# Six expert mixtures transposed by the DMA in 16-bit halves in place of TensorE

## The diff under test

For batches 0 to 5 the transpose leaves TensorE. GpSimd parts the float32 mixture into its low and high 16-bit halves (`part_halves`), one DMA of the SP queue transposes both (`turn_halves`), GpSimd joins them into float32 again (`join_halves`), ScalarE makes the high part from that tile, and GpSimd, in place of VectorE, makes the low part (`mix_low` of GpSimd). Buffers are two deep. Batches 6 and 7 stay as they were. The high parts of batches 0 and 1 move behind the second choice of experts, and the calls of `project` and `finish` stand elsewhere among the blocks. The waits of `project` and `finish` on each other are unchanged.

```diff
         ow_lo = ow_lo_t[:, :].rearrange("p (c n) -> p c n", c=C)
         ow = ow_t[:, :].rearrange("p (c n) -> p c n", c=C)
+        halves = [zq_t[:, C * P * i:C * P * (i + 1)].bitcast(U16) for i in range(2, 6)]
+        joined = [zq_t[:, C * P * i:C * P * (i + 1)] for i in range(6, 8)]
         last_mixT = zq_t[:, 0:C * P]
         last_term = zq_t[:, C * P:(C + 1) * P]
...
             sp.dma_start(raw[P - 1:P, e % RAW, 1, :], expert_b[e:e + 1, :]).then_inc(bias_in[e], 16)
+        def result(sp, b):
+            sp.wait_ge(y_ready, b + 1)
+            sp.dma_start(by_channel(out, b), xv[:, b, :]).then_inc(results_out, 16)
+        def turn_halves(sp, b):
+            sp.wait_ge(halves_parted, b + 1)
+            if b >= 2:
+                sp.wait_ge(halves_joined, b - 1)
+            sp.dma_start_transpose(halves[2 + b % 2].rearrange("p (k n) -> p k n", n=P),
+                                   halves[b % 2]).then_inc(halves_turned[b % 2], 16)
         @block.sync
...
                     raw_bias(sp, e - 1)
             raw_bias(sp, E - 1)
-            for b in range(B - 1):
-                sp.wait_ge(y_ready, b + 1)
-                sp.dma_start(by_channel(out, b), xv[:, b, :]).then_inc(results_out, 16)
+            for b in range(BG + 1):
+                turn_halves(sp, b)
+            result(sp, 0)
+            result(sp, 1)
+            turn_halves(sp, BG + 1)
+            for b in range(2, B - 1):
+                result(sp, b)
             sp.wait_ge(y_ready, B + 1)
             sp.dma_start(by_channel(out, B - 1), xv[:, B - 1, :]).then_inc(results_out, 16)
...
                 pool.tensor_tensor(xv[:, b, :], xv[:, b, :], obias[:, :], ALU.add).then_inc(bias_added, 1)
+            def part_halves(b):
+                pool.wait_ge(mixed_in, added(b, EP - 1))
+                if b >= 2:
+                    pool.wait_ge(halves_turned[b % 2], 16 * (b // 2))
+                pool.tensor_copy(halves[b % 2].rearrange("p (k f) -> p k f", k=2),
+                                 mix[:, b % BG, :].bitcast(U16).rearrange("p (f k) -> p k f", k=2)).then_inc(halves_parted, 1)
+            def join_halves(b):
+                pool.wait_ge(halves_turned[b % 2], 16 * (b // 2 + 1))
+                if b >= 2:
+                    pool.wait_ge(mixture_high_ready, b - 1)
+                pool.tensor_copy(joined[b % 2].bitcast(U16).rearrange("p (f k) -> p k f", k=2),
+                                 halves[2 + b % 2].rearrange("p (k f) -> p k f", k=2)).then_inc(halves_joined, 1)
+            def mix_low(b):
+                pool.wait_ge(mixture_high_ready, b + 1)
+                pool.tensor_tensor(mixT_lo[:, b % 2], joined[b % 2], mixT_hi[:, b % 2].bitcast(F32),
+                                   ALU.subtract).then_inc(pool_mixture_low_ready, 1)
             pool.memset(kpad[:, L:L + P], 0.0).then_inc(constants_ready, 1)
...
             for n in range(2, 8):
                 add_bias(n)
+            part_halves(0)
+            part_halves(1)
+            for b in range(BY_DMA):
+                join_halves(b)
+                mix_low(b)
+                if b + 2 < BY_DMA:
+                    part_halves(b + 2)
         @block.scalar
...
             def mixed(b):
-                act.wait_ge(mixture_transposed, b + 1)
+                if b < BY_DMA:
+                    act.wait_ge(halves_joined, b + 1)
+                else:
+                    act.wait_ge(mixture_transposed, b + 1 - BY_DMA)
                 if b >= 2:
                     act.wait_ge(projected, b - 1)
-                act.activation(mixT_hi[:, b % 2], obank[:, 0:C * P], ACT.Copy).then_inc(mixture_high_ready, 1)
+                turned = joined[b % 2] if b < BY_DMA else obank[:, 0:C * P]
+                act.activation(mixT_hi[:, b % 2], turned, ACT.Copy).then_inc(mixture_high_ready, 1)
             for c in range(C):
...
             activate(13)
             activate(14)
-            mixed(0)
             z_high(6)
             z_high(7)
             activate(15)
             activate(16)
-            mixed(1)
             route(1)
             activate(17)
             route_gates(1)
+            mixed(0)
             activate(18)
             activate(19)
+            mixed(1)
+            activate(20)
+            activate(21)
             mixed(2)
-            for n in range(20, 24):
-                activate(n)
+            activate(22)
+            activate(23)
             mixed(3)
-            for n in range(24, 27):
-                activate(n)
+            activate(24)
+            activate(25)
+            activate(26)
             mixed(4)
             activate(27)
...
             for c, turned in enumerate((obank, red[1])):
-                act.wait_ge(mixture_transposed, B + c)
+                act.wait_ge(mixture_transposed, B + c - BY_DMA)
                 act.activation(last_mixT[:, P * c:P * (c + 1)], turned[:, 0:P], ACT.Copy).then_inc(mixture_high_ready, 1)
...
                 pe.wait_ge(mixed_in, added(b, EP - 1))
-                if b:
-                    pe.wait_ge(mixture_low_ready, b)
-                else:
-                    pe.wait_ge(act_queries_evacuated, 2 * (LOADS - 1))
                 for c in range(C):
                     last = pe.transpose(obank[:, P * c:P * (c + 1)], mix[:, b % BG, P * c:P * (c + 1)], ident[:, :])
...
                 own = mix[:, (B - 1) % BG, :]
-                pe.wait_ge(mixture_low_ready, B - 1)
+                pe.wait_ge(mixture_low_ready, B - 1 - BY_DMA)
                 pe.wait_ge(mixed_in, 2 * len(BLOCKS))
                 pe.transpose(obank[:, 0:P], own[:, 0:P], ident[:, :]).then_inc(mixture_transposed, 1)
...
                 if b:
                     pe.wait_ge(y_ready, b)
-                pe.wait_ge(mixture_low_ready, b + 1)
+                if b < BY_DMA:
+                    pe.wait_ge(pool_mixture_low_ready, b + 1)
+                else:
+                    pe.wait_ge(mixture_low_ready, b + 1 - BY_DMA)
                 for c in range(C):
                     hi, lo = mixT_hi[:, b % 2, P * c:P * (c + 1)], mixT_lo[:, b % 2, P * c:P * (c + 1)]
...
             experts(13, *BLOCKS[13])
             experts(14, *BLOCKS[14])
-            mix_transposed(0)
             z_transposed(6)
             z_transposed(7)
             experts(15, *BLOCKS[15])
             experts(16, *BLOCKS[16])
-            mix_transposed(1)
             route_logits(1)
             experts(17, *BLOCKS[17])
...
             experts(18, *BLOCKS[18])
             experts(19, *BLOCKS[19])
-            mix_transposed(2)
             project(0)
             experts(20, *BLOCKS[20])
...
             experts(22, *BLOCKS[22])
             experts(23, *BLOCKS[23])
-            mix_transposed(3)
             project(2)
-            for n in range(24, 27):
-                experts(n, *BLOCKS[n])
+            experts(24, *BLOCKS[24])
             project(3)
-            mix_transposed(4)
+            experts(25, *BLOCKS[25])
+            experts(26, *BLOCKS[26])
             experts(27, *BLOCKS[27])
+            project(4)
             experts(28, *BLOCKS[28])
-            mix_transposed(5)
-            project(4)
             experts(29, *BLOCKS[29])
-            experts(30, *BLOCKS[30])
             project(5)
             mix_transposed(6)
+            experts(30, *BLOCKS[30])
             experts(31, *BLOCKS[31])
             project(6)
...
                 if k == 0 and b >= BG:
-                    dve.wait_ge(mixture_transposed, b - BG + 1)
+                    dve.wait_ge(halves_parted, b - BG + 1)
                 acc = mix[:, b % BG, :]
                 first, second = [gates[:, b, 2 * k + e:2 * k + e + 1] for e in range(2)]
...
             accumulate(13, *BLOCKS[13])
             accumulate(14, *BLOCKS[14])
-            mix_low(0)
             z_low(6)
             z_low(7)
             accumulate(15, *BLOCKS[15])
-            mix_low(1)
             choose_values(1)
             choose_experts(1)
...
             accumulate(16, *BLOCKS[16])
             accumulate(17, *BLOCKS[17])
+            accumulate(18, *BLOCKS[18])
+            accumulate(19, *BLOCKS[19])
+            accumulate(20, *BLOCKS[20])
             finish(0)
-            mix_low(2)
-            for n in range(18, 21):
-                accumulate(n, *BLOCKS[n])
+            accumulate(21, *BLOCKS[21])
+            accumulate(22, *BLOCKS[22])
             finish(1)
-            for n in range(21, 24):
-                accumulate(n, *BLOCKS[n])
+            accumulate(23, *BLOCKS[23])
+            accumulate(24, *BLOCKS[24])
             finish(2)
-            mix_low(3)
-            for n in range(24, 27):
-                accumulate(n, *BLOCKS[n])
+            accumulate(25, *BLOCKS[25])
+            accumulate(26, *BLOCKS[26])
             finish(3)
-            mix_low(4)
             accumulate(27, *BLOCKS[27])
             accumulate(28, *BLOCKS[28])
             finish(4)
-            mix_low(5)
             accumulate(29, *BLOCKS[29])
```

(8 more changed lines are left out.)

## The program it belongs to

```
x = x + tanh(g_xattn) * conv_attention(ctx, ctx, layernorm(x))      # long convolution, 16 heads of 8
z = layernorm(x)
probs = softmax(z @ router_w + router_b);  p, i = top_k(probs, 2);  p = p / sum(p)
gates = sum_k p[k] * onehot(i[k])                                  # 8 experts
expert_out[e] = gelu(z @ expert_w[e] + expert_b[e])
mixture = sum_e gates[e] * expert_out[e]                           # 128 rows x 256 of each of 8 batches
x = x + tanh(g_ffn) * (mixture @ out_w + out_b)
```

## The kernel as it stood

| | |
|---|---|
| Time, median of 3 | 110.54 us (110.53 to 110.79) |
| The profiled execution: time | 110.7 us |
| The profiled execution: span | 108.9 us |
| TensorE (PE) busy | 102.8 us, 94% |
| VectorE (DVE) busy | 86.3 us, 79% |
| ScalarE (ACT) busy | 58.7 us, 54% |
| GpSimd (POOL) busy | 54.1 us, 50% |
| Chain that ended last | PE 83%, DMA 12%, DVE 1% |
| Mean granted TensorE clock | 0.992 |

### One profiled run, no edit

One profiled execution on the slowest core, in us unless ns is written; L12 is line 12 of the kernel. 1 busy time (PEld: TensorE's weight loads), 2 busy tenths in 40 slices (PEclk: granted clock), 3 DMA queues, 4 the chain that ended last, 5 costly groups with the idle time before them and its releaser, 6 DMA issues.

```text
span 108.9 us, 1951 instructions
## 1 busy us (share of the span) xinstructions
PE 102.8 (94%) x592; PEld 87.5 (80%) x592; DVE 86.3 (79%) x295; ACT 58.7 (54%) x149; POOL 54.1 (50%) x79
## 2 busy tenths in 40 slices
PE   3996999999999999999999999999999999999970
PEld 3994778788989988867898888887778888888950
DVE  0177699999998799999799996987389986867850
ACT  4063759475354548754599579855363344352520
POOL 3004998899999999920999799600000000000000
PEclk9999999999999999999999999999999999999996
DMA  2956999638847433011000000000000111011022
GB/s 75 291 173 155 276 369 328 192 95 196 278 143 225 156 121 100 0 44 53 6 3 0 0 0 0 0 0 0 0 0 8 46 48 48 0 51 26 23 75 75
DMA packets 10956, 10.02 MB, mean 92 GB/s; under 512 B 1306, under 2 KB 10946, under 8 KB 10946
## 3 DMA queue, kind: packets, MB, share of 16 engines
q1 hardware_dynamic: 9570, 8.85, 27.4%
q10 hardware_dynamic: 1376, 1.05, 3.4%
HBM read 8.82 MB, written 1.07 MB: 91 GB/s over the span
## 4 chain that ended last, share of the span: by engine, by line
PE 83%; DMA 12%; SPq 1%; DVE 1%; issue 0%
PE ring L896 13%; PE ring L804 13%; PE ring L898 13%; PE ring L897 13%; PE red L828 10%; PE ring L805 6%; DMA toep_t<-kpad_dram 6%; DMA kpad_dram<-mix_t 4%; DMA dcol<-in_L_xattn_D 2%; PE zbank L943 2%; PE zbank L944 2%; PE zbank L945 2%; PE obank L910 1%; PE ring L927 1%; PE red L853 1%; PE red L840 1%
## 5 line engine op out<-in xcount | busy, mean ns | idle before, releaser
L1182 DVE SCALAR_TENSOR_TENSOR mix_t<-ring,ctxT_t,mix_t 128x256 f32<-128x256 f32 x52 | 24.8, 483 | 5.3 <-ACT ring L638 3.7
L638 ACT ACTIVATE ring<-ring 128x512 f32<-128x512 f32 (+1 forms) x32 | 18.1, 567 | 19.7 <-PE ring L898 19.0
L896 PE MATMUL ring<-w_hi_t,zT_hi_t 128*128 128x512 f32 x60 | 24.4, 406 | 0.0
L898 PE MATMUL ring<-w_hi_t,zT_lo_t 128*128 128x512 f32 x60 | 23.5, 392 | 0.0
L897 PE MATMUL ring<-w_lo_t,zT_hi_t 128*128 128x512 f32 x60 | 23.4, 390 | 0.0
L383 POOL TENSOR_TENSOR kv_t<-ctxT_t 128x320 f32<-128x320 f32 x25 | 20.8, 860 | 1.4 <-DVE q_t L1058 0.9
L804 PE MATMUL ring<-kv_t,toep_t 128*128 128x288 f32 x64 | 21.3, 414 | 0.2
L805 PEld LDWEIGHTS ring<-kv_t,toep_t 128*128 128x128 f32 x64 | 12.2, 190 | 3.4
L1079 DVE TENSOR_TENSOR zq_t<-ring,qT_t 128x256 f32<-128x256 f32 x32 | 13.3, 416 | 0.6 <-PE ring L805 0.2
L898 PEld LDWEIGHTS ring<-w_hi_t,zT_lo_t 128*128 128x128 f32 x60 | 11.3, 188 | 2.5
L896 PEld LDWEIGHTS ring<-w_hi_t,zT_hi_t 128*128 128x128 f32 x60 | 11.3, 188 | 2.5 <-DVE mix_t L1182 0.2
(11 more groups left out here) (138 smaller groups left out, 173.9 us busy)
## 6 DMA issues: line engine op xcount, KB each, us to landing
ctx_t<-in_L_ffn_expert_w SPq DMA_DIRECT2D x8, 256.0 KB, 4.8
toep_t<-kpad_dram SPq DMA_DIRECT2D x3, 512.0 KB, 7.3
x_t<-in_x SPq DMA_DIRECT2D x8, 128.0 KB
out<-x_t SPq DMA_DIRECT2D x8, 128.0 KB
wlast_t<-in_L_ffn_expert_w SPq DMA_DIRECT2D x1, 768.0 KB, 6.3
ctx_t<-in_ctx ACTq DMA_DIRECT2D x2, 256.0 KB, 3.0
zq_t<-in_x ACTq DMA_DIRECT2D x2, 256.0 KB, 4.3
ctx_t<-in_ctx SPq DMA_DIRECT2D x2, 256.0 KB, 4.3
```

The source lines that it names most:

```text
L638: act.activation(y, y, ACT.Gelu_apprx_tanh).then_inc(gelu_ready, 1)
L896: pe.matmul(y, hi, whi, start=(c == 0), stop=False)
L898: last = pe.matmul(y, lo, whi, start=False, stop=(c == C - 1))
L1182: dve.scalar_tensor_tensor(out=acc, in0=block_bank(n)[:, L * e:L * (e + 1)], scalar=gate, in1=acc, op0=ALU.mult, op1=ALU.add).then_inc(mix ...
```

## Measured

Run time went up by 6.6%.

The changed kernel takes 117.86 us (median of 4, 117.25 to 119.38) against 110.53 us (110.48 to 110.79). The ratio is 1.066, 95% interval 1.061 to 1.071, with one disturbed execution of the changed kernel left out. It is slower by 6.6%. The forecast was 116.5 us, 113.8 to 120.0.

The account below looks back on a forecast made before the run. TensorE in program order was taken as the bound from 62 us on; +7.0 us of projection waits, -1.3 us of transposes and 0.3 us for the first high part gave about 116.5 us, range 113.8 to 120.0.

Parts of the forecast that it names:

- The saving: TensorE from 62 us on: six mixtures' transposes taken away, about 0.22 us each mixture, saves 1.3 us.
- The waits: TensorE before projections 1 to 6: each waits for finish, behind the sums of a new block; +7.0 us in all.
- The DMA under the waits: Between projections: parting to splitting mostly hidden if a turn takes under about 4.5 us; 8 us would add some 3 us.
- The other side: VectorE, relieved of six low parts, never makes finish late; only removed transposes count: 109.3 us; chance 0.05 faster.

## Looking back

### Why the prediction was right, and which term was too small

The change takes six mixtures' transposes from TensorE to a DMA with GpSimd at both ends, and places the projections and the additions behind them differently. It was forecast at 116.5 us and measured at 117.86 us, 6.6% above the kernel before (110.53 us).

**Main cause.** The new order, not the DMA. A projection may only start when VectorE has emptied the one bank `zbank` by its addition for the batch before, and that addition was put behind the gated sums of the block that TensorE had just made. With VectorE's six additions alone moved two or three blocks earlier the changed kernel took 111.9 us. The kernel before, still transposing on TensorE but with the new order, took 119.1 us. The changed kernel with the additions and projections back in the old order took 109.5 us, where the kernel before took 110.6 us beside it. What the earlier additions had left above that was mostly of the same kind: with the high parts of three batches and one low part placed earlier as well, the kernel took 110.2 us.

**The saving.** The prediction gave 0.22 us for a mixture's two transposes and 1.3 us for six mixtures, with 0.3 given back at the first projection, so 1.0 us. The DMA's way with the old order gained 1.1 us (109.52 against 110.61 us), after the 0.4 us that the first projection waits for the low part made after the routing. That holds.

**The waits.** Each was taken as 2.15 us from a block's end, through its gelu, its two sums and the addition, to the next projection, less the 1.38 us of every block between. By the starts of the projections in the trace of the changed kernel, less the work between them (a projection 0.71, a block 1.38, a pair of transposes 0.23, the last block about 1.44 us):

| Projection | blocks since the one the addition stands behind | forecast, us | measured, us |
|---|---|---|---|
| 1 | 1, behind a backlog of sums | 1.6 | 1.7 |
| 2 | 1 | 0.77 | 0.94 |
| 3 | 0 | 2.15 | 2.32 |
| 4 | 1 | 0.77 | 0.92 |
| 5 | 1 | 0.77 | 0.94 |
| 6 | 1 (the last), with a low part behind the addition | 1.1, of it 0.2 there before | 1.3 |
| sum | | 7.2 | 8.1 |

The measured column comes from the starts 80.30, 85.45, 89.86, 94.27, 100.04, 104.45 and 109.50: 89.86 - 85.45 = 4.41, less 0.71 + 2 x 1.38 = 3.47, is 0.94. The term that was too small is this one, by 0.9 us in all. Two things are in it. The projection started 2.20 us after the block behind which the addition stands, rather than 2.15 (for projection 2: the block's last matmul started at 87.43, with 0.23 us from one such matmul to the next, and the projection at 89.86). And the projection itself took 0.1 us longer where it had waited: its second matmul started 0.23 us behind the first (89.86, 90.09), where it is 0.11 to 0.12 us in one that followed a block with no wait, neither of the matmul nor of its weight load. The sum, 8.1 - 0.2 - 1.1 = 6.8 us, is near the 6.6 us by which the two profiled spans differ (115.5 - 108.9). The median of the changed kernel is 7.3 us above before. Its four times are 117.25, 117.34, 118.37 and 119.38 us, those of before lie between 110.48 and 110.79, and what makes the former spread was not looked into.

**The DMA under the waits.** The prediction said that parting, turning, joining and splitting would be mostly hidden if a turn took under about 4.5 us, and had no row for the turn. A turn took 2.4 us from issue to landing (3.2 at the most). No projection's wait ended with a DMA, and the low part of batch 2 was ready 3.8 us before its projection. Those of batches 4 and 5 were ready only 0.3 us before theirs, but because ScalarE's high part stood behind a new gelu: GpSimd waited 6.8 and 3.0 us for it. That is why these two became the next limit (0.54 us each) once the additions alone had been moved. In the old order, where the projections come closer, only the first one waited for GpSimd, 0.4 us. So the DMA was hidden as forecast.

**The other side.** Named was that VectorE, relieved of six low parts, would keep the additions from ever coming late. It was relieved (84.0 us busy against 86.3) and they came late all the same: the addition stands in program order behind sums that wait for a gelu (VectorE idled 2.16 us before the sums of block 22), so the lighter load didn't help.

The Trainium skill, "VectorE: DVE Perf Modes", section "Rules for kernel authors", has TensorE do a 128x128 transpose where a PSUM destination is fine, and the crossbar of the DMA otherwise. By duration the trace agrees: one turn by the DMA took 2.4 us, a pair of transposes 0.22 us of TensorE. As a choice for this kernel the measurement decides the other way: with the DMA, in the old order, it was faster by 1.1%, since TensorE was the full engine and the DMA's time lay beside it.

### What to carry to other kernels

When an engine's result frees a bank that the bottleneck needs, place the freeing instruction as early as its input allows; behind work that waits for the bottleneck's newest output, it makes a loop through three engines, and here six such places cost some 8 us of waiting. The same goes for whatever else the bottleneck needs next: three high parts one gelu earlier and one low part one block earlier were worth another 1.7 us. Before judging a change that moves work and also reorders it, split the two: here the move alone gained 1.1% and the order alone lost 7.3%. The distance to keep is read from the trace of before, as the time from a block's last matmul to the end of what follows it (here 2.2 us), to be covered by other work of the bottleneck (here at least two blocks of 1.38 us).

### What the runs showed of the hardware

- A DMA transpose of a 128x512 tile of 16-bit elements within SBUF, as four 128x128 blocks, landed 2.4 us after its issue in the median and 3.2 at the most. The instruction itself stood 1.2 us on the SP queue in the median, 2.1 at the most.
- GpSimd's copy of 128x512 16-bit elements took 0.61 us where it parted the halves (reading every second element) and 0.76 us where it joined them (writing every second). Its subtraction of 128x256 float32 took 0.73 us, VectorE's 0.42 us.
- A projection that had waited started its second matmul 0.19 to 0.23 us after the first; one that followed a block with no wait, neither of the matmul nor of its weight load, 0.11 to 0.12 us. In the kernel before it was also 0.20 us behind a pair of transposes, without a recorded wait (88.12, 88.32), so these rows don't show that the wait itself is the cause.
